# Residual add of the output tiles moved from VectorE to TensorE, with a new slot table

## The diff under test

In the 12 steps with both projection and output, VectorE still scales the output tile by `rms` and `ln_w` into `osb`, but no longer adds the residual. TensorE adds the scaled tile onto the residual in PSUM by a product with the identity (`start=False`), and ScalarE copies the sum to `osb`. The slots of outputs and z blocks move. Apart from that, the first softmax's matrix columns are made between the last broadcasts of x0 (image 0). The last step's output is as it was.

```diff
--- before.py
+++ after.py
@@ -62,23 +62,25 @@
 
 XC_PE = (6, 16, 26, 36)
 CONV_PE = (10, 20, 30, 40)
-Z_PE = (14, 24, 34, 46)
+Z_PE = (16, 28, 40, 44)
 XD_PE = 48
 DT_PE = (54, 54, 60, 60)
-OUT_PE = (8, 18, 28, 38)
+OUT_PE = (8, 20, 32, 47)
+ADD_PE = (13, 25, 37, 51)
 XC_ACT = (8, 18, 28, 38)
 CONV_ACT = (14, 24, 34)
 NORM_ACT = (2, 2)
-RT_ACT = (46, 60)
+RT_ACT = (50, 60)
 ZSILU_ACT = 12
 SILU_ACT = 44
-Z_ACT = (16, 26, 36, 48)
+Z_ACT = (18, 30, 42, 46)
 XD_ACT = 52
 SOFTPLUS_ACT = (56, 62)
 DT_ACT = (58, 64)
 U_DVE = (28, 31)
-OUT_ACT = (10, 20, 30, 40)
-OUT_DVE = (5, 10, 15, 21)
+OUT_ACT = (10, 22, 34, 49)
+OD_ACT = (14, 26, 38, 52)
+OUT_DVE = (5, 11, 17, 24)
 GATE_DVE = (16, 16, 0, 0)
 JOINTS_POOL = (60, 68)
 YG_ACT = (35, 35, 3, 3)
@@ output counts
+        def out_adds(n):
+
+            b, g = divmod(n, NG)
+            return ((NG - 2) * b + g) * GTILES
@@ TensorE, in ahead(w, b)
                 if w == COLUMNS_PE:
-                    if b == 0:
-                        broadcast_x0()
-                    softmax_columns(b)
+                    for c in range(NG):
+                        if b == 0:
+                            broadcast_x0(c)
+                        if c == NG - 3:
+                            x1_columns(b)
+                        if c == NG - 2:
+                            extremes(b)
+                    x2_columns(b)
@@ TensorE, in output(v, n, q, proj, following)
                 if part_of == 1:
                     for h in range(CC):
-                        last = nc.tensor.transpose(bank[:, C + h * P:C + (h + 1) * P],
-                                                   rt[:, h, i * P:(i + 1) * P], ident[:])
+                        last = nc.tensor.matmul(bank[:, C + h * P:C + (h + 1) * P],
+                                                rt[:, h, i * P:(i + 1) * P], ident[:], start=(h == 0),
+                                                stop=(h == CC - 1), is_transpose=True, skip_group_check=True)
                     last.then_inc(s_of, 1)
+
+            def add_to_residual(v, n):
+
+
+                for i in steps(ADD_PE, v):
+                    pe.wait_ge(s_on, n * GTILES + (i + 1))
+                    nc.tensor.matmul(pbank[:, 1, C:2 * C], ident[:], osb[:, i, :], start=False, stop=True,
+                                     skip_group_check=True).then_inc(s_oa, 1)
@@ TensorE, in step
                         if outp:
                             output(v, n - 1, 1 - q, proj, following)
+                            if proj:
+                                add_to_residual(v, n - 1)
@@ ScalarE
+            def copy_output(v, n):
+
+
+                for i in steps(OD_ACT, v):
+                    act.wait_ge(s_oa, out_adds(n) + (i + 1))
+                    nc.scalar.activation(osb[:, i, :], pbank[:, 1, C:2 * C], ACT.Copy).then_inc(s_od, 1)
+
@@ ScalarE, in step
                             output(v, n - 1, proj)
+                            if proj:
+                                copy_output(v, n - 1)
@@ VectorE, in step
                 def after(w):
 
-                    if prev:
-                        for i in steps(OUT_DVE if proj else LAST_OUT_DVE, w):
+                    if prev and not proj:
+                        for i in steps(LAST_OUT_DVE, w):
                             add_residual(i, n - 1, pbank[:, 1, :])
```

More of the change, by code:

```diff
@@ L429, in build @@
         s_on = sem("out_normed")
+        s_oa = sem("residual_added")
         s_od = sem("out_done")
@@ L678, in ahead, with broadcast_x0 @@
                 if w == COLUMNS_PE:
-                    if b == 0:
-                        broadcast_x0()
-                    softmax_columns(b)
[L683 to L693, removed]
+                    for c in range(NG):
[6 more added lines that the diff above has]
+                    x2_columns(b)
+            def broadcast_x0(c):
+                f, r = divmod(c, RC)
+                if r == 0:
+                    pe.wait_ge(s_r3d, f + 1)
+                if c >= 6:
+                    pe.wait_ge(s_x0d, c - 5)
+                nc.tensor.matmul(seq(psum[:, c % 6, :]), ident[0:3 * RC, r:r + 1].to_broadcast([3 * RC, P]),
+                                 raw[0:3 * RC, f, :, TAPS - 1:], start=True, stop=True).then_inc(s_x0f, 1)
             def keep_busy(times, columns):
@@ L699, in keep_busy, with x1_columns @@
                     nc.tensor.matmul(psum[:, 7, 0:GT // 2], ident[:], columns, start=True, stop=True)
-            def softmax_columns(b):
+            def x1_columns(b):
                 pe.wait_ge(s_x1l, b * 64 + 64)
@@ L707, in softmax_columns, with extremes @@
                                  stop=True)
+            def extremes(b):
                 pe.wait_ge(s_ext, b + 1)
@@ L713, in softmax_columns, with x2_columns @@
                 last.then_inc(s_x1f, 1)
+            def x2_columns(b):
                 pe.wait_ge(s_x2l, b * 48 + 48)
```

## What the kernel has to compute

```python
x = x + gate(_gn(x)) * _gn(x)            # layer 0: softmax over 4096 x 4096 scores gives one gate per pixel
x = x + mamba(_gn(x))                    # layer 1: residual of layer 1 is x + _gn(x), as mamba adds its own input

# mamba, along T = 64, for each of J = 64 sequences of an image, C = 256, DI = 512, NS = 16 states
xc, z = split(x @ W_in.T)
xc = silu(causal_conv4(xc) + conv_b)
dt_in, Bm, Cm = split(xc @ W_xproj.T)
dt = softplus(dt_in @ W_dt.T + b_dt)
h = exp(dt * A) * h + dt * xc * Bm       # per channel and state, step by step over T
y = sum(h * Cm) + xc * D_skip
out = (y * silu(z)) @ W_out.T
out = out * rsqrt(mean(out * out) + 1e-6) * ln_w
return out + res
```

## Baseline

| | before |
|---|---|
| time, median of 3 runs | 2138.7 us (2138.48 to 2139.18) |
| the profiled execution's own time | 2138.51 us |
| span of its slowest core (all: 2126.0 to 2136.6) | 2136.6 us |
| VectorE (DVE) busy | 1997.9 us (94%) |
| GpSimd (POOL) busy | 1780.3 us (83%) |
| TensorE (PE) busy | 1660.3 us (78%) |
| ScalarE (ACT) busy | 1488.5 us (70%) |
| mean granted TensorE clock of that core | 0.875 |

### Its profile

One profiled execution on the slowest core, in us unless ns is written; L12 is line 12 of the kernel. 1 busy time (PEld: TensorE's weight loads), 2 busy tenths in 40 slices (PEclk: granted clock), 3 DMA queues, 4 the chain that ended last, 5 costly groups with the idle time before them and its releaser, 6 DMA issues.

```text
span 2136.6 us, 22980 instructions; the slowest of 8 cores (2126.0 to 2136.6 us)
## 1 busy us (share of the span) xinstructions
PE 1660.3 (78%) x7464; PEld 1065.7 (50%) x7464; DVE 1997.9 (94%) x1891; ACT 1488.5 (70%) x2237; POOL 1780.3 (83%) x792
## 2 busy tenths in 40 slices
PE   7876887878787878786766777787878797878755
PEld 3213455655555555555541144464646564655545
DVE  3799699999999999999789978999999999999997
ACT  3895567676767676868769927677676867676843
POOL 3003499999999999998969939999999999999995
PEclk8566998999898999898786789999999999989878
DMA  5000355555655555559730006555565655565653
GB/s 139 22 0 0 90 162 168 165 172 164 169 167 165 159 174 167 176 160 199 186 121 10 0 2 174 163 166 168 163 178 164 172 167 169 163 177 162 174 164 90
DMA packets 171025, 296.52 MB, mean 139 GB/s; under 512 B 20288, under 2 KB 38272, under 8 KB 170132
## 3 DMA queue, kind: packets, MB, share of 16 engines
q1 hardware_dynamic: 170904, 295.04, 48.0%
HBM read 285.43 MB, written 9.54 MB: 138 GB/s over the span
## 4 chain that ended last, share of the span: by engine, by line
DVE 40%; issue 25%; POOL 13%; PE 9%; ACT 8%; DMA 3%; SPq 1%; DVEq 0%; POOLq 0%; ACTq 0%
DVE psum L1755 9%; POOL drive L1487 8%; DVE psum L1782 7%; DVE prod L1782 6%; DVE arena L1618 5%; DVE prod L1764 5%; ACT arena L1211 4%; POOL prod L1476 3%; DVE prod L1790 3%; PE psum L998 3%; DMA arena<-bc_rows 2%; PE psum L673 1%; DVE prod L1762 1%; ACT psum L1393 1%; POOL xT L1527 1%
## 5 line engine op out<-in xcount | busy, mean ns | idle before, releaser
L1487 POOL TENSOR_TENSOR drive<-arena 128x1024 f32<-128x1024 f32 x512 | 1197.4, 2368 | 30.9 <-DMA arena<-bc_rows 18.8
L1393 ACT ACTIVATE psum<-arena,amat 128x512 f32<-128x512 f32 x1024 | 665.5, 683 | 343.5 <-DVE prod L1764 231.1
L998 PE MATMUL psum<-ident,prod 128*128 128x128 f32 x4096 | 581.1, 298 | 304.1 <-DVE prod L1764 188.6
L998 PEld LDWEIGHTS psum<-ident,prod 128*128 128x128 f32 x4096 | 509.3, 154 | 464.5 <-DVE prod L1764 295.9
L1755 DVE TENSOR_TENSOR_SCAN psum<-psum,drive 128x512 f32<-128x512 f32 x464 | 540.6, 1211 | 12.7 <-POOL drive L1487 8.4
L1476 POOL TENSOR_TENSOR prod<-prod,arena 128x1024 f32<-128x1024 f32 x176 | 415.5, 2361 | 38.6 <-DVE prod L1782 35.9
L1782 DVE TENSOR_TENSOR_SCAN prod<-psum,drive 128x1024 f32<-128x1024 f32 x176 | 401.5, 2281 | 4.7 <-ACT psum L1393 4.3
L1618 DVE CUSTOM_DVE_ANT_0 arena<-arena 128x4096 f32<-128x4096 f32 x56 | 249.1, 4493 | 7.3 <-ACT arena L1211 7.3
L1782 DVE TENSOR_TENSOR_SCAN psum<-psum,drive 128x1024 f32<-128x1024 f32 x104 | 237.7, 2285 | 13.7 <-ACT psum L1393 12.1
L890 PE MATMUL psum<-raw,cdiag 128*128 128x512 f32 x448 | 217.6, 614 | 0.0
L1211 ACT ACTIVATE arena<-arena,nm,x1c 128x4096 f32<-128x4096 f32 x56 | 212.4, 3795 | 5.4 <-DVE num L1618 5.0
(11 more groups left out here) (177 smaller groups left out, 1874.2 us busy)
## 6 DMA issues: line engine op xcount, KB each, us to landing
arena<-bc_rows SPq DMA_DIRECT2D x1024, 256.0 KB, 4.0
arena<-x SPq DMA_DIRECT2D x32, 256.0 KB, 9.1
out<-osb SPq DMA_DIRECT2D x32, 256.0 KB, 4.2
arena<-x_rows SPq DMA_DIRECT2D x6, 1024.0 KB, 6.1
win<-win_t SPq DMA_DIRECT2D x1, 1024.0 KB, 11.2
bc_rows<-arena SPq DMA_DIRECT2D x16, 64.0 KB, 3.1
wout<-wout_t SPq DMA_DIRECT2D x1, 512.0 KB, 5.2
wx<-wxp SPq DMA_DIRECT2D x1, 256.0 KB, 8.2
```

Of the source, the lines that this page charges most:

```text
L998: last = nc.tensor.matmul(ybank[:, kk, m * P:(m + 1) * P], prod[:, w % SLOTS, kk, m * P:(m + 1) * P], ident[:], start=False, stop=(w % NS ...
L1393: nc.scalar.activation(hbank[:, w % 2, kk, :], dt_sb[:, q, k, :], ACT.Exp, scale=amat[:, k, s:s + 1]).then_inc(s_da, 1)
L1487: nc.gpsimd.tensor_tensor(drive[:, (n * PAIRS + w) % DRIVES, :, :], u_sb[:, q, 2 * half:2 * half + 2, :], b_sb[:, w % 4:w % 4 + 1, :].to_b ...
```

## Timing with the edit

Slower: a run takes 3.1% more time than it did.

The change made the kernel slower: 2207.9 us (median of 4 runs, 2202.9 to 2211.9) against 2138.9 us, a ratio of 1.0312 with a 95% interval of 1.0287 to 1.0337, so 66.7 us by the ratio. In some executions of any of these kernels the cores of one die show a lower granted clock and the time is some per cent longer; ratios are taken without those executions. The profiled execution has a span of 2204.2 us on its slowest core (all cores 2192.3 to 2204.2), 67.6 us above the 2136.6 us of before.

What follows compares the result with a forecast made beforehand. VectorE was taken to bound the touched steps; output losses less gains gave net +1.2 to +2.7 us a step, times 12: 14 to 32 us, first softmax giving back under 1 us. Forecast 2155 us, 8 in 10 between 2122 and 2174.

Steps and rivals of the forecast that it cites:

- the right two chains: Third output on pair 16, losing 1.3 to 2.3 us a step; fourth at half pair 47, about 1.1 us more.
- the fourth output's term: At half pair 47 it waits for the last z block's copy; scan of pair 24 delayed, about 1.1 us a step.
- VectorE as the bound of the steps: In the steps the change touches, VectorE hardly idles, so its time per pair is the kernel's time.
- 48 adds off the path: 4 adds a step leave VectorE in 12 steps a core, about 0.36 us each off the path, 17 us in all.
- the third output on pair 16: TensorE is already full there; late root, turned-back copies and decays delay pair 18, losing 1.3 to 2.3 us a step.
- The two other outputs: The two outputs outside the bad slots fit and give 0.9 us a step back.
- The first softmax: Outside the per-step terms, it gives back under 1 us.
- The way to the other side: TensorE at full clock through pair 16, roots in time, no new stall: 17 us whole, 2121 us; chance of faster 0.29.

## Review

### Why the prediction was wrong

The main cause of the loss is the new places of the outputs and z blocks, not the add's new way: with the places alone, and the add still on VectorE, the kernel was 1.0298 of before, with the whole change 1.0312, and with the new add in the old places 1.0066. The direction was foreseen, and by the right two chains; the step that failed is the size of the fourth output's term, priced with TensorE at its full clock.

- The prediction took VectorE as the bound of the steps, its time per pair as the kernel's time. That was right for added waits and wrong for freed time. A wait put on VectorE came through in full (5.58 us in a step, times 12, is 67.0 us of 67.6 in the spans). Work taken from it did not come back: with the 48 adds left out and nothing put in their place the kernel was at 1.0022 (0.9984 to 1.006).
- It valued 48 adds off the path at 17 us in all. They measured nothing. On one core, with the adds left out, VectorE worked 16.1 us less in the twelve steps and waited 20.5 us more. 8.3 us of that were for TensorE's sums at the gate of pair 16 (where y is multiplied by silu(z)), which ran slower in 11 of 12 steps instead of 5 (in one step 3.32 us at a granted clock of 0.56 against 1.97 us at 1.00); 6.1 us were for GpSimd's drives, 5.9 us for ScalarE's decays.
- It said that the third output on pair 16 loses 1.3 to 2.3 us a step, as its root holds the turned-back copies and the decays of pair 18. The mechanism was right: the trace shows 0.47 us for the root and 1.07 us for those decays. Pairs 16 and 17 took 10.11 us against 7.49, so +2.62 us in that step. Of that, 0.85 us is at the gate of pair 16, where VectorE waited 1.17 us and the forecast kept the 0.32 us of before: the sums of pair 15 took 3.21 us at a granted clock of 0.59 there. Moving the third output one pair on took the kernel from 1.0312 to 1.0245, with intervals that overlap, and the stretch from pair 16 to the next pair 0 from 57.9 to 56.9 us.
- It said that the fourth output waits for the last z copy and its root is 1.1 us late, at 1.1 us a step. The mechanism was right and the size was the largest miss: the wait for the root was 2.78 us, and pairs 23 and 24 took 3.17 us more. The forecast counted half an output and a sum at 0.9 us each behind the copy. After 2.41 us of standing still TensorE's granted clock was 0.53, and the two filled 3.43 us instead of 1.8 us. In the two of twelve steps in which the clock stayed at 1.00 behind the same wait, the root was 1.11 us late, as forecast; in the other ten 2.69 to 2.79 us. With the root's square behind the decays of pair 25 and the scaling in pair 25 the kernel fell from 1.0312 to 1.0127, more than half of the loss.
- Pair 23 stood in no term. The forecast had its scan start on time at 633.3; it got 1.15 us of waiting for its decays behind ScalarE's silu (pairs 20 to 22: +0.55 us). Without the fourth output's scaling and add in pair 21 VectorE was at the end of pair 22 sooner, and ScalarE, which first stood 0.96 us for the third z block in its new place, began the silu 0.55 us later, both counted from the scan of pair 18.
- The two other outputs were to give 0.9 us a step back: pairs 5 to 13 gave 0.71 us. The first softmax was to give back under 1 us: its first big exponential began at 64.45 us against 64.55 on the slowest cores and at 61.71 against 61.50 on core 2, so nothing.
- The sum itself: the terms as they stand (1.3 to 2.3, plus 1.1, less 0.9) make +1.5 to +2.5 us a step, where the forecast gave +1.2 to +2.7; measured was +5.58 us. Of the 3.1 to 4.1 us above that, 2.1 us are the fourth output, 0.85 us the gate of pair 16, 0.55 us pair 23. The likeliest time was 2155 us, and 2208 us lay above the whole range.

The way to the other side, full clock through pair 16 and every root in time, did not come about; and the run with the adds left out shows that even without any work put in their place the 17 us would not have come.

Not settled: why the clock falls behind one wait and not behind another of the same length. The places decide whether it hurts: with both late outputs moved it fell as well (0.59 in the 3.4 us behind a wait of 2.41 us), and VectorE had no wait for the root there. No run took the z blocks and the outputs back one by one, so which of the two moves delays ScalarE ahead of pair 23 is read from the trace alone.

### What to carry to other kernels

Before counting work taken from the busiest engine as time won, ask what that engine will wait for once it is early. Here VectorE had 103.9 and GpSimd 100.9 us of a 104 us step, and leaving out 1.4 us a step of VectorE's work won nothing, though GpSimd's busy time would have left room for it: less than a third of the new waits were for GpSimd, the rest for TensorE and ScalarE, which were busy for 84.6 and 75.9 us. The cheapest test is to leave the work out and put nothing in its place; one such kernel prices the whole idea before its rewrite.

In a schedule of fixed places, follow each moved item through all its hops (products, square, root, scaling) against the instant its consumer wants it, and remember that an engine in program order passes its wait on to what stands behind it: moving the two late outputs alone won back 42 of the 67 us (1.0312 to 1.0114). A place where TensorE first stands still and then has the urgent work is to be costed at both levels of the clock: here it made a root 1.11 or 2.78 us late.

### What the runs showed of the hardware

TensorE's granted clock was down behind many of its short waits: a wait of 2.41 us ahead of half an output (then 0.53), one of 2.64 us ahead of the sums of pair 15 in the change (then 0.59), one of 2.79 us ahead of the same sums with the adds left out (then 0.56). It was not down behind all: in another step of the same core a wait of 2.41 us ahead of the same half output was followed by 1.00. A wait of 2.34 us ahead of the sums in the kernel before was followed by 1.00 on one core, and one of 2.35 us by 0.71 on another (in 609.1 to 611.6 us). So work of nominally 0.9 us can take 1.7 to 1.9 us, and whether it does differs from core to core and from step to step in the same program.
